# Attention kernel: scores four tiles ahead of the value products instead of three, with five places for the probabilities

## The chip, the cores and the metric

The kernel runs on one core of a Trainium2 chip. The metric is the time of one execution on the device, in microseconds; lower is better. The kernel before was timed three times: 3194.61, 3206.21 and 3212.68 us, median 3206.21 us.

## What is computed

The reference normalises `x` (2 batches of 2048 tokens, 1024 channels) by groups of 32 channels and adds to it the result of a masked attention with 16 heads of 64 elements. Eight heads look back (`LB`), eight look ahead (`LA`).

```python
q, k, v = (einsum('bnd,hed->bhne', xf, W) for W in (Wq, Wk, Wv))
s = einsum('bhqe,bhke->bhqk', q, k) / sqrt(64)
s = where(mask, s, finfo.min)            # i >= j (LB) or i <= j (LA)
o = einsum('bhqk,bhke->bhqe', softmax(s), v)
...
o = concatenate([o_lb, o_la], axis=1).reshape(B, T * F, D)
x = x + einsum('bnd,od->bno', o, Wo)
```

## The kernel before, in words

The first part (`project`, about the first 1100 us) makes q, k and v and stores them in memory, each as a high part and a low part in the fp32r format. The second part (`attend`) is the one that the change touches. It runs 32 heads one after the other (2 batches of 8 heads, of 2 kinds), 31 of which have a head before them whose last stage they finish.

A head has 4 stages (a stage is a block of 512 queries) and 40 score tiles of 128 keys by up to 512 queries. The first head kind has tiles 0 to 3 in stage 0, 4 to 11 in stage 1, 12 to 23 in stage 2, 24 to 39 in stage 3. The last four tiles of a stage touch the diagonal: they are 512, 384, 256 and 128 columns wide and get a mask by a third matmul (L1195). All others are 512 wide. The other kind has the same widths.

The order of work is written out by hand in `slots`: a head has 40 slots, and each engine goes through the same list of steps and issues its own part of every step, strictly in that order. Slot t holds, in this order: "max" of unit t+23 (a product of scores only to find row maxima: PE L1164 into one of three `turning` banks, read by DVE at L1085, with a mask at L1079 where it touches the diagonal); "scores" of tile t+`AHEAD`; then, in some slots only, "diagonal" and "shift" (below), "invert", "spread" and "divide" of a stage, "leave", "round high/low", "project" and "add"; and last "values" of tile t. Numbers of 40 and above are the next head's.

What the steps are:

- scores(n): PE multiplies q and k into one of two score banks (L1192, L1195, L1197). ACT then takes the exponential twice, into `probs` (L1011) and rounded into `p_high` (L1015). The low part `p_low` = `probs` - `p_high` is one subtraction (L878), by POOL for tiles with n % 4 of 0, 1 or 2 and by DVE where n % 4 is 3. On DVE the step scores(n) issues the subtraction of tile n-1.
- values(t): PE multiplies v with `p_high` twice and with `p_low` once (L1211, L1213, L1215) into an accumulation bank.
- diagonal(s), shift(s): DVE makes a matrix `diagonal` from the row maxima of stage s (L889), PE turns it into a row (L1174), ACT copies it (L1003) to a row of q that the scores of stage s need. diagonal(2) stands in slot 4 and shift(2) in slot 6; diagonal(3) in 17 and shift(3) in 19.
- leave(3) of the head before stands in slot 0 (ACT copies the accumulated stage to `acc_s`, L1023), and its invert, spread and divide in slots 1, 2 and 3 (DVE: L1112 and L1114, L1119, and the two halves of `o_full` at L1133). divide(1) stands in slot 16.
- round high (ACT, L1035, slots 4 and 5) and round low (DVE, `o_low`, L1139, slots 6 and 7) split the finished head for its output product, "project" (PE, L1229, from slot 9 on).

Of the kernel before, what the change touches and what calls it, by code (L numbers as in the profile page):

```python
# [9 lines left out]
ALU = mybir.AluOpType  # L10
# [592 lines left out]
STAGES = T // NQ  # L603
S_TILES = 40
M_UNITS = 40
AHEAD = 3
M_AHEAD = 23
PAIRS = G_HEADS // 2
RR = T // 16
# [101 lines left out]
def attend(nc, x_res, wo, qk_h, qk_l, v_h, v_l, out):  # L711
    with ExitStack() as ctx:
        def sb(name, shape, dt=F32):
            return ctx.enter_context(nc.sbuf_tensor(name, shape, dt))
# [10 lines left out]

        VC = 3 * E + 1
        v = sb("v", [P, 2, TOK, VC], F32R)
        probs = sb("probs", [P, 4, NQ])
        p_high = sb("p_high", [P, 4, NQ], F32R)
        p_low = sb("p_low", [P, 4, NQ], F32R)  # L730
        acc_s = sb("acc_s", [P, NQ])
        inv_c = sb("inv_c", [E, NQ // 32])
        inv = sb("inv", [E, NQ])
# [13 lines left out]
        def bank(name):  # L747
            return ctx.enter_context(nc.psum_tensor(name, [P, NQ], F32))

        scores = [bank(f"scores{n}") for n in range(2)]  # L750
        turning = [bank(f"turning{n}") for n in range(3)]
        acc = [bank(f"acc{n}") for n in range(2)]
        rows_bank = bank("rows")

# [75 lines left out]
        taken_by = list(places)  # L830

        def turn_bank(step, i, p, n):
            return turning[places[step, 2 * i + p, n] % 3]

        def wait_turn(eng, step, i, p, n):

            place = places[step, 2 * i + p, n]
            if place >= 3:
                before, head, unit = taken_by[place - 3]
                if before == "max":  # L840
                    eng.wait_ge(max_read, head * M_UNITS + unit + 1)
                else:
                    eng.wait_ge(shift_ready, head * STAGES + unit + 1)

        def count(i, p, per_head, n):

            return i * (2 * per_head) + (p * per_head + n)

        def taken(members, n):

# [21 lines left out]
        def low_part(eng, done, kind, i, p, n):  # L872

            part = slice(0, score_tile(kind, n % S_TILES)[5])
            wait_high(eng, i, p, n)

            reached(eng, weighed, count(i, p, S_TILES, n - 3))
            eng.tensor_tensor(p_low[:, n % 4, part], probs[:, n % 4, part],  # L878
                              p_high[:, n % 4, part].bitcast(F32), ALU.subtract).then_inc(done, 1)

        def first_head(i, p):
            return isinstance(i, int) and (i, p) == (0, 0)
# [113 lines left out]
        @block.scalar  # L996
        def _(act):
            def do(step, kind, i, p, n):
                if step == "shift":

                    act.wait_ge(row_ready, count(i, p, STAGES, n + 1))
                    qb = n if kind == LB else STAGES - 1 - n
                    nc.scalar.activation(q2[E:E + 1, p, qb * NQ:(qb + 1) * NQ],  # L1003
                                         turn_bank("shift", i, p, n)[E:E + 1, :],
                                         ACT.Copy).then_inc(shift_ready, 1)
                elif step == "scores":
                    cols = score_tile(kind, n)[5]
                    act.wait_ge(scored, count(i, p, S_TILES, n + 1))

                    wait_low(act, i, p, n - 4)  # L1010
                    nc.scalar.activation(probs[:, n % 4, 0:cols], scores[n % 2][:, 0:cols], ACT.Exp,  # L1011
                                         scale=SCALE).then_inc(exp_done, 1)
                    if n % 4 in HIGH_ACT:
                        reached(act, weighed, count(i, p, S_TILES, n - 3))
                        nc.scalar.activation(p_high[:, n % 4, 0:cols], scores[n % 2][:, 0:cols], ACT.Exp,  # L1015
                                             scale=SCALE).then_inc(high_act, 1)
                elif step == "leave":


                    tiles = -1 if n == 3 else 2 * (n + 1) * (n + 2) - 1  # L1020
                    act.wait_ge(weighed, count(i, p, S_TILES, tiles + 1))
                    reached(act, o_ready, count(i, p, STAGES, -1 if n == 3 else n))
                    nc.scalar.activation(acc_s[:, :].rearrange("p (a j r) -> p a j r", a=2, j=JP),  # L1023
                                         acc[n % 2][:, :].rearrange("p (r j a) -> p a j r", j=JP, a=2),
                                         ACT.Copy).then_inc(acc_copied, 1)
                elif step == "weights":
                    act.wait_ge(wo_loaded[n % 2], 16 * (n // 2 + 1))
                    nc.scalar.activation(wo_h[:, n // 2, (n % 2) * NQ:(n % 2 + 1) * NQ], res[:, n % 2, :],
                                         ACT.Copy).then_inc(wo_high, 1)
                elif step == "round high":  # L1030
                    act.wait_ge(o_ready, count(i, p, STAGES, 0))

                    reached(act, projected, count(i, p, 2, -2))
                    js = slice(n * JP // 2, (n + 1) * JP // 2)
                    nc.scalar.activation(o_high[:, js, :], o_full[:, js, :], ACT.Copy).then_inc(o_high_ready, 1)  # L1035

            heads(act, do)

        @block.vector
        def _(dve):  # L1040
# [16 lines left out]
            def both_parts(kind, i, p, n):  # L1057

                if n % 4 in HIGH_DVE:
                    cols = score_tile(kind, n % S_TILES)[5]  # L1060
                    dve.wait_ge(exp_done, count(i, p, S_TILES, n + 1))

                    reached(dve, weighed, count(i, p, S_TILES, n - 3))
                    nc.vector.tensor_copy(p_high[:, n % 4, 0:cols],
                                          probs[:, n % 4, 0:cols]).then_inc(high_dve, 1)
                if n % 4 in LOW_DVE:
                    low_part(dve, low_dve, kind, i, p, n)

# [83 lines left out]
        def _(pe):  # L1152
            pe.wait_ge(consts, 5)

            def do(step, kind, i, p, n):
# [20 lines left out]
                elif step == "scores":  # L1176
# [5 lines left out]

                        pe.wait_ge(shift_ready, count(i, p, STAGES, s + 1))

                    if (n - 2) % 4 in HIGH_ACT:
                        wait_one(pe, high_act, HIGH_ACT, i, p, n - 2)
                    else:
                        reached(pe, exp_done, count(i, p, S_TILES, n - 1))
                    keys = slice(j * P, (j + 1) * P)
                    queries = slice(qb * NQ + col, qb * NQ + col + cols)  # L1190
                    to = scores[n % 2]
                    nc.tensor.matmul(to[:, 0:cols], k1[:, p, keys], q1[:, p, queries], start=True, stop=False)  # L1192
                    if square is not None:

# [4 lines left out]
                elif step == "values":  # L1199
                    s, at, _, j, col, cols, _ = score_tile(kind, n)  # L1200
                    first, final = at == 0, at == 4 * (s + 1) - 1
                    if n == 0:

                        pe.wait_ge(v_loaded[p], 32 * (i + 1))
                    if first:

                        reached(pe, acc_copied, count(i, p, STAGES, s - 1))
                    wait_low(pe, i, p, n)
                    high, low = p_high[:, n % 4, 0:cols], p_low[:, n % 4, 0:cols]
                    sums = acc[s % 2]  # L1210
                    nc.tensor.matmul(sums[:, col:col + cols], v[:, p, j, 0:P], high, start=first, stop=False,  # L1211
                                     skip_group_check=True)
                    nc.tensor.matmul(sums[0:E + 1, col:col + cols], v[:, p, j, P:VC], high, start=False,  # L1213
                                     stop=False, skip_group_check=True)
                    nc.tensor.matmul(sums[:, col:col + cols], v[:, p, j, 0:P], low, start=False, stop=final,  # L1215
                                     skip_group_check=True).then_inc(weighed, 1)
                elif step == "project":
                    half, piece = n // 12, n % 12
                    if n == 0:
                        pe.wait_ge(o_low_ready, count(i, p, 2, 0))  # L1220
                    if piece == 0:

                        reached(pe, added, count(i, p, 2, half - 2))
                    cols = slice(half * NQ, (half + 1) * NQ)
                    products = [(j, o, w) for j in range(JP)
                                for o, w in ((o_high, wo_h), (o_high, wo_l), (o_low, wo_h))]
                    for k in range(piece * 2, piece * 2 + 2):
                        j, o, w = products[k]
                        last = nc.tensor.matmul(rows_bank[:, :], o[:, j, :], w[:, j, cols],  # L1229
                                                start=(k == 0), stop=(k == 23))  # L1230
                    if piece == 11:
                        last.then_inc(projected, 1)
# [43 lines left out]
```

## Time and profile before

| | |
|---|---|
| median of three runs | 3206.21 us (3194.61 to 3212.68) |
| the profiled execution: time, span | 3198.2 us, 3196.4 us |
| PE busy | 3094.5 us, 97% of the span |
| DVE busy | 1947.2 us, 61% |
| ACT busy | 1600.9 us, 50% |
| POOL busy | 1271.4 us, 40% |

The busy share is a mean over two very different parts: the projections, in which DVE, ACT and POOL do little, and the attention, in which they are busy most of the time. Ends of matmuls are modelled, so starts are the better guide on PE.

### The profile page before, as it was taken

The numbers are of one execution on the slowest core, as the hardware profiler recorded it, in microseconds if no ns is written. First come the engines' busy times: TensorE is split into PE (matmuls) and PEld (weight loads), VectorE is DVE, ScalarE is ACT, GpSimd is POOL, SyncE is SP. The second block draws the span as 40 slices with busy tenths as digits, with TensorE's granted clock in tenths as the row PEclk, the third lists the DMA queues.
The fourth block names the chain that finished last, engine by engine and source line by source line (L and its number), as shares of the span: only waits on it lengthen the run. The fifth ranks groups of instructions, "written<-read, shape, count | busy, mean of one in ns | idle before, by whom it ended". The sixth has DMA issues, their size and how long they took to land.

```text
span 3196.4 us, 42508 instructions
## 1 busy us (share of the span) xinstructions
PE 3094.5 (97%) x14500; PEld 2512.7 (79%) x14500; DVE 1947.2 (61%) x3574; ACT 1600.9 (50%) x3188; POOL 1271.4 (40%) x1004
## 2 busy tenths in 40 slices
PE   6999999999999779999999999999999999999998
PEld 4788888888888658787878787888888788878886
DVE  6222212411121188887787788778877887788874
ACT  4210212211121056766666666666666766676665
POOL 4000001100000145656565556555655555565554
PEclk9999999999999979999999999999999999999999
DMA  3546734633533553533353334324433443344330
GB/s 129 174 128 156 210 125 119 197 122 102 139 119 98 116 113 82 109 78 72 80 106 77 69 86 101 79 67 92 100 73 67 98 94 73 70 101 88 73 73 20
DMA packets 352199, 325.50 MB, mean 102 GB/s; under 512 B 276225, under 2 KB 276225, under 8 KB 339713
## 3 DMA queue, kind: packets, MB, share of 16 engines
q1 hardware_dynamic: 352000, 323.02, 40.8%
q8 instruction: 105, 1.72, 0.2%
q14 instruction: 94, 0.76, 0.1%
HBM read 205.52 MB, written 117.44 MB: 101 GB/s over the span
## 4 chain that ended last, share of the span: by engine, by line
PE 56%; DVE 8%; issue 1%; DMA 0%; ACT 0%; SPq 0%; POOL 0%; DVEq 0%; ACTq 0%
PE rows L1229 12%; PE scores L1197 7%; PE acc L1211 7%; PE acc L1215 7%; PE turning L1164 7%; PE acc L1213 7%; PE scores L1192 7%; DVE o_full L1133 2%; DVE part_max L1085 2%; PE turning L1174 1%; PE scores L1195 1%; DVE diagonal L889 1%; DVE inv L1112 1%; DVE inv L1119 1%; DVE p_low L878 0%
## 5 line engine op out<-in xcount | busy, mean ns | idle before, releaser
L878 POOL TENSOR_TENSOR p_low<-probs,p_high 128x512 fp32r<-128x512 f32 (+2 forms) x960 | 1198.9, 1260 | 854.0 <-ACT p_high L1015 558.5
L1011 ACT ACTIVATE probs<-scores 128x512 f32<-128x512 f32 (+3 forms) x1280 | 684.5, 535 | 589.9 <-PE scores L1197 574.2
L1085 DVE TENSOR_REDUCE part_max<-turning 128x1 f32<-128x512 f32 (+3 forms) x1280 | 766.1, 603 | 213.2 <-PE turning L1164 190.1
L1015 ACT ACTIVATE p_high<-scores 128x512 fp32r<-128x512 f32 (+3 forms) x1280 | 679.8, 531 | 0.0
L418 DVE TENSOR_TENSOR stage_l<-proj,stage_h 128x512 fp32r<-128x512 f32 x192 | 132.1, 690 | 698.4 <-ACT stage_h L410 670.2
L410 ACT ACTIVATE stage_h<-proj 128x512 fp32r<-128x512 f32 x192 | 114.7, 599 | 829.5 <-PE proj L341 443.7
L1164 PE MATMUL turning<-k,q 128*128 128x512 f32 (+3 forms) x1280 | 472.0, 371 | 18.5 <-DMA k<-qk_l 17.3
L1197 PE MATMUL scores<-q,k 128*128 128x512 f32 (+3 forms) x1280 | 488.5, 382 | 0.0
L1192 PE MATMUL scores<-q,k 128*128 128x512 f32 (+3 forms) x1280 | 470.2, 367 | 1.2 <-ACT p_high L1015 1.1
L1211 PE MATMUL acc<-p_high,v 128*128 128x512 f32 (+3 forms) x1280 | 466.3, 364 | 5.2 <-DVE p_low L878 5.0
L1215 PE MATMUL acc<-p_low,v 128*128 128x512 f32 (+3 forms) x1280 | 468.3, 366 | 0.0
L1213 PE MATMUL acc<-p_high,v 128*65 128x512 f32 (+3 forms) x1280 | 462.0, 361 | 0.0
L341 PE MATMUL proj<-xh,wh 128*128 128x512 f32 x896 | 349.7, 390 | 4.4 <-DVE wl L383 4.4
L341 PE MATMUL proj<-xl,wh 128*128 128x512 f32 x896 | 349.5, 390 | 0.0
L341 PE MATMUL proj<-xh,wl 128*128 128x512 f32 x896 | 349.4, 390 | 0.0
L1215 PEld LDWEIGHTS acc<-p_low,v 128*128 128x128 f32 x1280 | 241.5, 189 | 91.3 <-issue 1.3
L1164 PEld LDWEIGHTS turning<-k,q 128*128 128x128 f32 x1280 | 244.1, 191 | 63.8 <-issue 17.7
L1211 PEld LDWEIGHTS acc<-p_high,v 128*128 128x128 f32 x1280 | 242.3, 189 | 49.3 <-DVE p_low L878 5.9
L1192 PEld LDWEIGHTS scores<-q,k 128*128 128x128 f32 x1280 | 242.2, 189 | 42.3 <-ACT p_high L1015 2.5
L1197 PEld LDWEIGHTS scores<-q,k 128*128 128x128 f32 x1280 | 242.4, 189 | 30.6
L260 POOL TENSOR_TENSOR xl<-xs,xh 128x1024 fp32r<-128x1024 f32 x16 | 39.1, 2459 | 524.0 <-ACT xh L464 524.0
L1229 PE MATMUL rows<-wo_h,o_high 128*128 128x512 f32 x512 | 206.2, 403 | 6.7 <-DVE o_low L1139 5.3
(93 smaller groups left out, 4310.6 us busy)
## 6 DMA issues: line engine op xcount, KB each, us to landing
qk_h<-stage_h SPq DMA_DIRECT2D x128, 256.0 KB, 2.5
qk_l<-stage_l SPq DMA_DIRECT2D x128, 256.0 KB, 3.0
q<-qk_h SPq DMA_DIRECT2D x64, 512.0 KB, 6.2
k<-qk_h SPq DMA_DIRECT2D x64, 512.0 KB, 7.9
xs<-xT SPq DMA_DIRECT2D x40, 512.0 KB, 4.7
w_raw<-wqk SPq DMA_DIRECT2D x32, 512.0 KB, 4.0
v_h<-stage_h SPq DMA_DIRECT2D x64, 256.0 KB, 2.6
v_l<-stage_l SPq DMA_DIRECT2D x64, 256.0 KB, 3.0
```

Of the source, the lines that this page charges most:

```text
L341: last = nc.tensor.matmul(bank[4 * u + q][:, :], w[:, u, c, :], x[:, c, cols], start=(c == 0 and w is wh and x is xh), stop=(c == NC - 1 a ...
L878: eng.tensor_tensor(p_low[:, n % 4, part], probs[:, n % 4, part], p_high[:, n % 4, part].bitcast(F32), ALU.subtract).then_inc(done, 1)
L1011: nc.scalar.activation(probs[:, n % 4, 0:cols], scores[n % 2][:, 0:cols], ACT.Exp, scale=SCALE).then_inc(exp_done, 1)
L1015: nc.scalar.activation(p_high[:, n % 4, 0:cols], scores[n % 2][:, 0:cols], ACT.Exp, scale=SCALE).then_inc(high_act, 1)
L1085: nc.vector.tensor_reduce(part_max[:, s % 2, at, m:m + 1], bank_of[:, 0:cols], AX.X, ALU.max).then_inc(max_read, 1)
L1164: nc.tensor.matmul(to[:, 0:cols], q1[:, p, qc * P:(qc + 1) * P], k1[:, p, key:key + cols], start=True, stop=True).then_inc(max_scored, 1)
L1192: nc.tensor.matmul(to[:, 0:cols], k1[:, p, keys], q1[:, p, queries], start=True, stop=False)
L1197: nc.tensor.matmul(to[:, 0:cols], k2[:, p, keys], q2[:, p, queries], start=False, stop=True).then_inc(scored, 1)
L1211: nc.tensor.matmul(sums[:, col:col + cols], v[:, p, j, 0:P], high, start=first, stop=False, skip_group_check=True)
L1213: nc.tensor.matmul(sums[0:E + 1, col:col + cols], v[:, p, j, P:VC], high, start=False, stop=False, skip_group_check=True)
L1215: nc.tensor.matmul(sums[:, col:col + cols], v[:, p, j, 0:P], low, start=False, stop=final, skip_group_check=True).then_inc(weighed, 1)
L1229: last = nc.tensor.matmul(rows_bank[:, :], o[:, j, :], w[:, j, cols], start=(k == 0), stop=(k == 23))
```

## The change

Scores are issued four tiles ahead of the values of the same slot, and the buffers `probs`, `p_high` and `p_low` have five places. There are still two score banks and three turning banks; their numbers have names now. The wait of PE before scores(n) is for the same event as before (`p_high` of tile n-2), written with a helper. Line numbers behind the constants are 4 to 7 higher.

```diff
-AHEAD = 3
+AHEAD = 4
+
+P_PLACES = 5
+SCORE_BANKS = 2
+TURN_BANKS = 3
...
-        probs = sb("probs", [P, 4, NQ])
-        p_high = sb("p_high", [P, 4, NQ], F32R)
-        p_low = sb("p_low", [P, 4, NQ], F32R)
+        probs = sb("probs", [P, P_PLACES, NQ])
+        p_high = sb("p_high", [P, P_PLACES, NQ], F32R)
+        p_low = sb("p_low", [P, P_PLACES, NQ], F32R)
...
-            reached(eng, weighed, count(i, p, S_TILES, n - 3))
-            eng.tensor_tensor(p_low[:, n % 4, part], probs[:, n % 4, part],
-                              p_high[:, n % 4, part].bitcast(F32), ALU.subtract).then_inc(done, 1)
+            reached(eng, weighed, count(i, p, S_TILES, n - P_PLACES + 1))
+            eng.tensor_tensor(p_low[:, n % P_PLACES, part], probs[:, n % P_PLACES, part],
+                              p_high[:, n % P_PLACES, part].bitcast(F32), ALU.subtract).then_inc(done, 1)
...
-                    wait_low(act, i, p, n - 4)
+                    wait_low(act, i, p, n - P_PLACES)
...
-                    if (n - 2) % 4 in HIGH_ACT:
-                        wait_one(pe, high_act, HIGH_ACT, i, p, n - 2)
-                    else:
-                        reached(pe, exp_done, count(i, p, S_TILES, n - 1))
+                    wait_high(pe, i, p, n - SCORE_BANKS)
...
-                    to = scores[n % 2]
+                    to = score_bank(i, p, n)
```

On DVE, at the start of the second head, the order before was this, from the row maxima of unit 23 (slot 0) to the rounding in slot 6. `p_low` 128x128 is tile 3, `p_low` 128x512 is tile 7; the `part_max` with a masked `turning` ahead of it is unit 27, in slot 4.

```order
L878 TENSOR_TENSOR p_low<-probs,p_high 128x128
L1112 STREAM_TRANSPOSE inv<-acc_s 64x512
L1114 RECIPROCAL inv_c<-inv 64x16
L1085 TENSOR_REDUCE part_max<-turning 128x1
L1119 STREAM_TRANSPOSE inv<-inv_c 64x512
L1085 TENSOR_REDUCE part_max<-turning 128x1
L1133 TENSOR_TENSOR o_full<-acc_s,inv 64x8x32 x2
L1079 TENSOR_TENSOR turning<-turning,beyond 128x128
L1085 TENSOR_REDUCE part_max<-turning 128x1
L889 TENSOR_TENSOR diagonal<-eye,minus_max 128x512
L1085 TENSOR_REDUCE part_max<-turning 128x1
L878 TENSOR_TENSOR p_low<-probs,p_high 128x512
```

The order now, at the same place (tile 3 stands further ahead, in slot 0):

```order
L1119 STREAM_TRANSPOSE inv<-acc_s 64x512
L1121 RECIPROCAL inv_c<-inv 64x16
L1092 TENSOR_REDUCE part_max<-turning 128x1
L1126 STREAM_TRANSPOSE inv<-inv_c 64x512
L1092 TENSOR_REDUCE part_max<-turning 128x1
L1140 TENSOR_TENSOR o_full<-acc_s,inv 64x8x32 x2
L1086 TENSOR_TENSOR turning<-turning,beyond 128x128
L1092 TENSOR_REDUCE part_max<-turning 128x1
L885 TENSOR_TENSOR p_low<-probs,p_high 128x512
L896 TENSOR_TENSOR diagonal<-eye,minus_max 128x512
L1092 TENSOR_REDUCE part_max<-turning 128x1 x2
```

The subtraction of tile 7 has moved from behind the diagonal of stage 2 to just ahead of it.

On DVE in slots 16 and 17 of the same head the order before was this; `o_full` is that of divide(1), the `p_low` is tile 19, and the `diagonal` is that of stage 3:

```order
L1090 TENSOR_REDUCE minus_max<-part_max 128x4
L1133 TENSOR_TENSOR o_full<-acc_s,inv 64x8x32 x2
L1079 TENSOR_TENSOR turning<-turning,beyond 128x128
L1085 TENSOR_REDUCE part_max<-turning 128x1
L878 TENSOR_TENSOR p_low<-probs,p_high 128x512
L889 TENSOR_TENSOR diagonal<-eye,minus_max 128x512
```

and it is now:

```order
L1097 TENSOR_REDUCE minus_max<-part_max 128x4
L885 TENSOR_TENSOR p_low<-probs,p_high 128x512
L1140 TENSOR_TENSOR o_full<-acc_s,inv 64x8x32 x2
L1086 TENSOR_TENSOR turning<-turning,beyond 128x128
L1092 TENSOR_REDUCE part_max<-turning 128x1
L896 TENSOR_TENSOR diagonal<-eye,minus_max 128x512
```

The subtraction of tile 19 has moved from behind `o_full` to ahead of it.

On ACT around slot 0 the order before was this; the two 128 wide rows are tile 3, the 512 wide ones behind `acc_s` (leave(3)) are tiles 4 and 5:

```order
L1011 ACTIVATE probs<-scores 128x128
L1015 ACTIVATE p_high<-scores 128x128
L1023 ACTIVATE acc_s<-acc 128x512
L1011 ACTIVATE probs<-scores 128x512
L1015 ACTIVATE p_high<-scores 128x512
```

and it is now:

```order
L1018 ACTIVATE probs<-scores 128x128
L1022 ACTIVATE p_high<-scores 128x128
L1018 ACTIVATE probs<-scores 128x512
L1022 ACTIVATE p_high<-scores 128x512
L1030 ACTIVATE acc_s<-acc 128x512
```

Both exponentials of tile 4 have moved ahead of the copy to `acc_s`. In the same way every exponential, and every subtraction on POOL behind it, stands one slot earlier against leave, divide, shift and values.

## Rows read from the trace of the kernel before

**Rows 1.** Stretch: its length, busy PE, PEld, DVE, ACT, POOL, clock, DMA.

```profile
1216.70:3121.00 1904.30, 1884.83 (x9243) 1527.77 (x9242) 1534.36 (x2942) 1299.72 (x2702) 1123.41 (x901) 1.00 0.38 83
```

**Rows 2.** Waits in 1200 to 3150 us: total, times, longest.

```profile
PE turning L1174 <- DVE diagonal L889: 19.6, 31, 0.7
PEld rows L1229 <- DVE o_low L1139: 14.0, 31, 0.5
```

**Rows 3.** Waits of PE over the whole span: total, times, longest.

```profile
PE acc L1211 <- DVE p_low L878: 5.0, 2, 3.9
```

**Rows 4.** Timeline of PE, slots 0 to 9: start, duration, work.

```profile
1592.48 0.22 PE L1192 MATMUL scores<-q,k 128*128 128x128 f32 x1
...
1592.76 0.45 PE L1211 MATMUL acc<-p_high,v 128*128 128x512 f32 x1
...
1593.98 0.40 PE L1197 MATMUL scores<-q,k 128*128 128x512 f32 x1
1594.22 0.34 PE L1211 MATMUL acc<-p_high,v 128*128 128x384 f32 x1
...
1596.73 0.28 PE L1164 MATMUL turning<-k,q 128*128 128x128 f32 x1
...
1600.02 0.39 PE L1197 MATMUL scores<-q,k 128*128 128x384 f32 x1
1601.04 0.49 PE L1174 MATMUL turning<-diagonal,v 128*128 128x512 f32 x1 [0.63 <-DVE diagonal L889]
...
1604.96 0.39 PE L1197 MATMUL scores<-q,k 128*128 128x512 f32 x1
1605.37 0.50 PE L1229 MATMUL rows<-wo_h,o_high 128*128 128x512 f32 x1
```

**Rows 5.** Timeline of ACT, slots 0 to 5.

```profile
1593.29 0.60 ACT L1023 ACTIVATE acc_s<-acc 128x512 f32<-128x512 f32 x1
1594.42 0.60 ACT L1011 ACTIVATE probs<-scores 128x512 f32<-128x512 f32 x1 [0.52 <-PE scores L1197]
...
1599.88 0.63 ACT L1035 ACTIVATE o_high<-o_full 128x512 fp32r<-128x512 f32 x1 [1.12 <-DVE o_full L1133]
1600.42 0.58 ACT L1011 ACTIVATE probs<-scores 128x512 f32<-128x512 f32 x1
```

**Rows 6.** Timeline of DVE, slots 1 to 5.

```profile
1594.56 0.28 DVE L878 TENSOR_TENSOR p_low<-probs,p_high 128x128 fp32r<-128x128 f32 x1
1594.87 0.71 DVE L1112 STREAM_TRANSPOSE inv<-acc_s 64x512 f32<-64x512 f32 x1
...
1597.52 2.33 DVE L1133 TENSOR_TENSOR o_full<-acc_s,inv 64x256 f32<-64x256 f32 x2
...
1600.30 0.68 DVE L889 TENSOR_TENSOR diagonal<-eye,minus_max 128x512 fp32r<-128x512 f32 x1
...
1601.50 0.68 DVE L878 TENSOR_TENSOR p_low<-probs,p_high 128x512 fp32r<-128x512 f32 x1
```

**Rows 7.** Timeline of POOL, tiles 4 to 6 and 8 to 10.

```profile
1595.58 3.99 POOL L878 TENSOR_TENSOR p_low<-probs,p_high 128x512 fp32r<-128x512 f32 x3 [1.44 <-ACT p_high L1015]
1601.57 4.34 POOL L878 TENSOR_TENSOR p_low<-probs,p_high 128x512 fp32r<-128x512 f32 x3 [1.99 <-ACT p_high L1015]
```

**Rows 8.** DVE and POOL together (slot 11) and DVE alone (slot 16).

```profile
1609.46 2.16 DVE L1133 TENSOR_TENSOR o_full<-acc_s,inv 64x256 f32<-64x256 f32 x2
...
1610.04 1.29 POOL L878 TENSOR_TENSOR p_low<-probs,p_high 128x512 fp32r<-128x512 f32 x1 [0.24 <-ACT p_high L1015]
...
1618.37 0.84 DVE L1133 TENSOR_TENSOR o_full<-acc_s,inv 64x256 f32<-64x256 f32 x2
```

**Rows 9.** DVE, POOL and PE around diagonal(3) and shift(3), slots 17 to 19.

```profile
1620.25 0.69 DVE L889 TENSOR_TENSOR diagonal<-eye,minus_max 128x512 fp32r<-128x512 f32 x1
...
1620.69 1.40 POOL L878 TENSOR_TENSOR p_low<-probs,p_high 128x512 fp32r<-128x512 f32 x1 [2.42 <-PE acc L1215]
...
1622.74 0.39 PE L1174 MATMUL turning<-diagonal,v 128*128 128x512 f32 x1
```

More of the change, by code:

```diff
@@ L748, in bank @@
             return ctx.enter_context(nc.psum_tensor(name, [P, NQ], F32))
-        scores = [bank(f"scores{n}") for n in range(2)]
-        turning = [bank(f"turning{n}") for n in range(3)]
+        scores = [bank(f"scores{n}") for n in range(SCORE_BANKS)]
+        turning = [bank(f"turning{n}") for n in range(TURN_BANKS)]
         acc = [bank(f"acc{n}") for n in range(2)]
@@ L832, in turn_bank @@
         def turn_bank(step, i, p, n):
-            return turning[places[step, 2 * i + p, n] % 3]
+            return turning[places[step, 2 * i + p, n] % TURN_BANKS]
         def wait_turn(eng, step, i, p, n):
             place = places[step, 2 * i + p, n]
-            if place >= 3:
-                before, head, unit = taken_by[place - 3]
+            if place >= TURN_BANKS:
+                before, head, unit = taken_by[place - TURN_BANKS]
                 if before == "max":
@@ L847, in count, with score_bank @@
             return i * (2 * per_head) + (p * per_head + n)
+        def score_bank(i, p, n):
+            return scores[count(i, p, S_TILES, n) % SCORE_BANKS]
         def taken(members, n):
@@ L1008, in do @@
                     act.wait_ge(scored, count(i, p, S_TILES, n + 1))
-                    wait_low(act, i, p, n - 4)
-                    nc.scalar.activation(probs[:, n % 4, 0:cols], scores[n % 2][:, 0:cols], ACT.Exp,
+                    wait_low(act, i, p, n - P_PLACES)
+                    nc.scalar.activation(probs[:, n % P_PLACES, 0:cols], score_bank(i, p, n)[:, 0:cols], ACT.Exp,
                                          scale=SCALE).then_inc(exp_done, 1)
                     if n % 4 in HIGH_ACT:
-                        reached(act, weighed, count(i, p, S_TILES, n - 3))
-                        nc.scalar.activation(p_high[:, n % 4, 0:cols], scores[n % 2][:, 0:cols], ACT.Exp,
+                        reached(act, weighed, count(i, p, S_TILES, n - P_PLACES + 1))
+                        nc.scalar.activation(p_high[:, n % P_PLACES, 0:cols], score_bank(i, p, n)[:, 0:cols], ACT.Exp,
                                              scale=SCALE).then_inc(high_act, 1)
@@ L1061, in both_parts @@
                     dve.wait_ge(exp_done, count(i, p, S_TILES, n + 1))
-                    reached(dve, weighed, count(i, p, S_TILES, n - 3))
-                    nc.vector.tensor_copy(p_high[:, n % 4, 0:cols],
-                                          probs[:, n % 4, 0:cols]).then_inc(high_dve, 1)
+                    reached(dve, weighed, count(i, p, S_TILES, n - P_PLACES + 1))
+                    nc.vector.tensor_copy(p_high[:, n % P_PLACES, 0:cols],
+                                          probs[:, n % P_PLACES, 0:cols]).then_inc(high_dve, 1)
                 if n % 4 in LOW_DVE:
@@ L1208, in do @@
                     wait_low(pe, i, p, n)
-                    high, low = p_high[:, n % 4, 0:cols], p_low[:, n % 4, 0:cols]
+                    high, low = p_high[:, n % P_PLACES, 0:cols], p_low[:, n % P_PLACES, 0:cols]
                     sums = acc[s % 2]
```

## The prediction

> **What bounds the kernel now.** I read the busy time by stretches first. From 1216.7 to 3121.0 us, 30 heads of attention (1904.30 / 30 = 63.48 us each), PE is busy for 1884.83 us and the clock is 1.00 of full speed, its 2.4 GHz level [rows 1]. The stretch is bound by PE; it loses 19.5 us there, 0.65 us per head, and nothing else that the change touches can be gained. The list of waits says whose fault that is: PE waits 31 times for the `diagonal` of DVE, 19.6 us in all, and its weight loads 31 times for `o_low`, 14.0 us in all [rows 2]. Both come once a head. The wait that a longer lead of the scores would be expected to shorten, values for a `p_low`, is 5.0 us in two pieces in the whole span [rows 3]. So three tiles of lead already cover exponential and subtraction, and a fourth has almost nothing to cover. What the change can do lies in what it moves.
>
> The timeline then shows the once-a-head place. PE issues the last matmul of slot 6's scores at 1600.02 and shift(2) only at 1601.04, behind a gap of 0.63 [rows 4], right after `diagonal` ends at 1600.30 + 0.68 = 1600.98 [rows 6]. DVE runs without a gap from `inv` (1594.87) through `o_full` (1597.52, 2.33 long) to that diagonal. The second place is the output product in slot 9: 0.41 us from start to start (1604.96 to 1605.37) where 0.23 is usual, so 0.18 lost [rows 4].
>
> The 2.33 us of `o_full` are the key. In slot 16 the same pair takes 0.84 [rows 8]. In slots 3 and 11 POOL is subtracting at the same time (from 1595.58 for 3.99 us; from 1610.04 for 1.29) and the pair takes 2.33 and 2.16 [rows 6 to 8]. I read this as follows: a DVE instruction with two inputs in SBUF (`o_full`, `diagonal`, `p_low`, `o_low`) and a POOL subtraction don't run together. The one that comes second stands until the first is through, and of two DVE halves in a row POOL gets in between, if it was queued even a little ahead of the second. In numbers: a DVE half is free to start about 0.15 us before POOL's recorded end. In slot 3 POOL ends at 1595.58 + 3.99 = 1599.57 and the second half, about 0.42 long when free, ends at 1597.52 + 2.33 = 1599.85: it started at 1599.43.
>
> The Trainium skill, page "SBUF — State Buffer", on the engine-side ports, says the same more strictly: the second port pair of VectorE is shared with GpSimd, held exclusively for the whole instruction by whichever starts first, and a VectorE instruction with two SBUF inputs contends for it. A split of bandwidth would let me price a collision by the overlap only; by that rule, with which the rows here agree, the price jumps with the order of arrival.
>
> **The change, part by part.** Five places instead of four remove waits that don't bind: both orders give the same condition against the values of the slot before, and PE's wait before scores(n) is for tile n-2 as before. Cost 0 from either side. The number of instructions is the same. In the order of each engine, exponentials and POOL subtractions move one slot ahead of leave, divide and shift, and DVE's subtraction of tile 7 moves ahead of diagonal(2). I replay slots 0 to 9 of one head from the rows.
>
> 1. PE in slot 0 has scores(4) instead of scores(3): two 512 wide matmuls at 0.24 from start to start (1593.98 to 1594.22) against 0.28 for the three narrow ones (1592.48 to 1592.76), so slots 1 to 4 start 0.19 later [rows 4]. At slot 6 the sum of what was moved in (tile 10) and out (tile 3) is only +0.07: PE would be free for shift(2) at 0.07 later than before.
> 2. ACT does exp of tile 4 before leave(3). The last matmul of scores(4) now starts at 1592.48 + 0.23 = 1592.71; ACT follows 0.44 later (1593.98 to 1594.42), so exp at 1593.15, the rounded one at 1593.65, leave(3) at about 1594.17 to 1594.77 [rows 4, 5]. `inv` on DVE started at 1594.87, and tile 3's 0.28 us subtraction is only moved ahead of it: DVE starts its run at the same time as before. A change of 0, with 0.1 us of room; if leave came later, DVE would be later by as much.
> 3. POOL gets tile 4 at about 1594.3 instead of 1595.58, 5 at 1595.83 and 6 at 1597.08, until 1598.38 (1.3 us each) [rows 7]. `o_full` starts at 1597.52 as before, its first half waits until about 1598.23 and ends at 1598.65. Tile 7 is not POOL's, and tile 8's exponentials end about 1598.96 (PE's slot 4 starts at 1596.73 + 0.19, ACT follows), so POOL comes again at 1599.03, and the second half runs free: `o_full` ends at about 1599.09 instead of 1599.85. DVE gains 0.76.
> 4. DVE then does unit 27 and reaches the moved subtraction of tile 7 at 1599.54. POOL has held the port since 1599.05 with tile 8 and holds it to about 1600.2. So tile 7 runs 1600.2 to 1600.8. That is the cost of 0.60 (1600.90 to 1601.50 is such a step) plus a wait of 0.65.
> 5. ACT rounds `o_full` 0.03 after its end (1599.88 against 1599.85), then needs 0.54 to the next exponential [rows 5], of tile 9 (384 wide), and another 0.37 + 0.50: POOL is queued with tile 9 at about 1600.60. Diagonal(2) starts at about 1600.80. POOL was first, by 0.2 us, and goes first: about 1.0 us for 384 columns. Diagonal(2) is free at 1601.64 and ends at 1602.32, instead of 1600.98: 1.34 later.
> 6. PE itself comes 0.07 later, so its wait grows by 1.27. In slot 9 it is then late enough that `o_low` is ready, and the 0.18 lost there come back. Net 1.09 us per head, for 31 heads: 34 us.
>
> Two unknown terms. If tile 9 comes behind the diagonal (step 5 misses by 0.2 us), diagonal(2) ends at 1601.49: 0.51 - 0.07 - 0.18 = 0.26 per head, 8 us. That is the low bound of this place. The other is at slot 16, where DVE now subtracts tile 19 just before `o_full`. Before, POOL was idle there until 1620.69 and everything ran free, diagonal(3) ending at 1620.25 + 0.69 = 1620.94, 1.8 us ahead of PE (1622.74) [rows 9]. Now POOL's tile 20 comes a slot (1.8 us) earlier, at about 1618.9, just ahead of the first half at 1618.97, and costs 1.15; tile 21 comes at about 1620.4, and the second half at 1620.49. If POOL is first there too, DVE loses about 0.9 more, diagonal(3) is held by tile 22, ends at about 1623.1, and PE waits about 0.6 to 0.7 per head: 32 x 0.7 = 22 us. If not, diagonal(3) ends at 1622.5, just in time, and it costs 0. The margin of 0.1 us is below what this replay resolves; I take 0 and keep 22 for the range. Diagonal(0) and diagonal(1) keep their room in the same replay. Startup: at most the 5.0 us of [rows 3] can be gained; I take 0.
>
> The sum: the profiled execution took 3198.2 us (span 3196.4), 8 us below the median of three. 3198.2 + 34 = 3232; on the median, 3206 + 34 = 3240. Measurements of this kernel spread over 18 us, so about 0.5% (16 us) is what they can tell from no change. I forecast 3240.
>
> **The rivals.**
>
> A, both places lose: 34 + 22 = 56 us, 3254 to 3262. For it: the rows show that POOL got in between two halves with a lead of hundredths in slot 11 (1610.04, in the middle of the pair that began at 1609.46 [rows 8]). Against: it needs a second race to be lost.
>
> B, diagonal(2) escapes tile 9: +8 us, 3206 to 3214, which nobody could tell from no change. It needs POOL's tile 9 to be 0.2 us later than I work out, or DVE to be that much earlier. The case that the change does nothing at all, since the lead was already long enough, has the same time and is counted here.
>
> C, faster: `o_full` loses both collisions. POOL's tiles 4 to 6 now start 1.3 us earlier, and if they were through by 1597.6, `o_full` would end at 1598.4, tile 7 would be subtracted before tile 8 reaches POOL (1599.03 by step 3), and diagonal(2) would end near 1600.2, before PE needs it. Then both losses of today go: 0.63 + 0.18 = 0.81 per head, 25 us, 3173 to 3181. The point from which it decides is POOL's third subtraction ending 0.75 us earlier than in step 3; against it, ACT gets tile 6 from PE only in slot 2.
>
> **How the numbers follow.** The forecast has 0.38, A 0.28, B 0.22, C 0.08; 0.04 is left for others. The time is that of the forecast. The range leaves out C and the top of A: 3202 to 3264. B lies inside it, at the low end. For the likeliest case alone it is 3228 to 3246. Faster by over 0.5%: C and a little of the rest, 0.11. Within 0.5%: B and a little, 0.24. Slower: the forecast and A, 0.65.
>
> **What the profile after would show.** Step 2: `inv` still begins 0.1 us behind the end of `acc_s`. Step 3: POOL's run of three begins about 1.3 us earlier against `inv`, and `o_full` of slot 3 takes about 1.6 us instead of 2.33. Step 4: `p_low` of tile 7 on DVE recorded as about 1.3 instead of 0.68. Step 5: diagonal(2) recorded as about 1.5 long with POOL's 384 wide tile inside it. Step 6: the wait of PE for `diagonal` near 1.9 per head, some 58 us over 31 heads instead of 19.6, and the wait for `o_low` gone. Rival A: twice as many waits for `diagonal`, 62 instead of 31. What would make it wrong: a diagonal(2) of 0.68 us (rival B), or a DVE subtraction that is not held by POOL at all.

## The result, and the profile after

The changed kernel took 3233.31 us (median of four runs, 3231.79 to 3241.36), the kernel before 3203.12 us (median of four, 3194.61 to 3212.68). These two medians differ by 30 us. The ratio on record, which is not the quotient of the two medians (that is 1.0094), is 1.0114, with a 95% interval of 1.0096 to 1.0131: slower by 31 to 42 us. The forecast was +34 us, to 3240.

The profiled execution: 3232.87 us, span 3231.1 us (before 3196.4). First the stretch of [rows 1] again, from just ahead of head 1's shift(2) on. It ends 5 us short of 30 full heads and holds 29 of PE's once-a-head waits whole. The columns are length, busy PE, PEld, DVE, ACT, POOL, then clock and DMA:

```profile
1213.70:3155.00 1941.30, 1887.57 (x9224) 1538.41 (x9225) 1582.51 (x2935) 1294.32 (x2691) 1123.22 (x898) 0.99 0.36 81
```

PE is idle for 53.7 us now instead of 19.5, and the clock, 1.00 before, is 0.99. The waits of PE from 1200 to 3180 us, which answer to [rows 2]:

```profile
PEld turning L1181 <- DVE diagonal L896: 63.4, 31, 2.1
PE turning L1181 <- DVE diagonal L896: 57.2, 31, 1.9
```

57.2 us in 31 waits is 1.85 us each, where 19.6 stood. The wait for `o_low` is gone from the list. So is the wait of values for `p_low` [rows 3]. The place in one head, on DVE, against [rows 6]:

```profile
1598.79 1.58 DVE L1140 TENSOR_TENSOR o_full<-acc_s,inv 64x256 f32<-64x256 f32 x2
1600.30 0.28 DVE L1086 TENSOR_TENSOR turning<-turning,beyond 128x128 f32<-128x128 f32 x1
1600.62 0.29 DVE L1092 TENSOR_REDUCE part_max<-turning 128x1 f32<-128x128 f32 x1
1600.83 1.33 DVE L885 TENSOR_TENSOR p_low<-probs,p_high 128x512 fp32r<-128x512 f32 x1
1602.08 1.49 DVE L896 TENSOR_TENSOR diagonal<-eye,minus_max 128x512 fp32r<-128x512 f32 x1
```

POOL beside it, against [rows 7] (tile 8, then tile 9, which is 384 wide):

```profile
1600.31 1.29 POOL L885 TENSOR_TENSOR p_low<-probs,p_high 128x512 fp32r<-128x512 f32 x1 [0.65 <-ACT p_high L1022]
1601.88 1.14 POOL L885 TENSOR_TENSOR p_low<-probs,p_high 128x384 fp32r<-128x384 f32 x1 [0.27 <-ACT p_high L1022]
```

and PE:

```profile
1601.43 0.33 PE L1201 MATMUL scores<-q,k 128*128 128x256 f32 x1
1603.62 0.50 PE L1181 MATMUL turning<-diagonal,v 128*128 128x512 f32 x1 [1.85 <-DVE diagonal L896]
...
1607.65 0.40 PE L1201 MATMUL scores<-q,k 128*128 128x512 f32 x1
1607.88 0.40 PE L1233 MATMUL rows<-wo_h,o_high 128*128 128x512 f32 x1
```

`o_full` is down to 1.58 us from 2.33. Tile 7's subtraction stands until POOL has done with tile 8, and takes 1.33 instead of 0.68. POOL's tile 9 arrives at 1601.88, 0.20 us ahead of the diagonal's start at 1602.08, and the diagonal takes 1.49 instead of 0.68. The output product follows without a gap (0.23 us after the last scores).

One thing in the trace was not in the prediction. Here are five of the shift(2), with the two matmuls behind the one at 1473.16:

```profile
1213.89 0.67 PE L1181 MATMUL turning<-diagonal,v 128*128 128x512 f32 x1 [1.85 <-DVE diagonal L896]
...
1408.72 0.50 PE L1181 MATMUL turning<-diagonal,v 128*128 128x512 f32 x1 [1.86 <-DVE diagonal L896]
...
1473.16 0.55 PE L1181 MATMUL turning<-diagonal,v 128*128 128x512 f32 x1 [1.85 <-DVE diagonal L896]
1473.51 0.63 PE L1215 MATMUL acc<-p_high,v 128*128 128x512 f32 x1
1473.93 0.63 PE L1217 MATMUL acc<-p_high,v 128*65 128x512 f32 x1
...
1539.16 0.50 PE L1181 MATMUL turning<-diagonal,v 128*128 128x512 f32 x1 [1.85 <-DVE diagonal L896]
...
3160.21 0.50 PE L1181 MATMUL turning<-diagonal,v 128*128 128x512 f32 x1 [1.84 <-DVE diagonal L896]
```

From 1408.72 to 1473.16 a head takes 64.44 us, from 1473.16 to 1539.16 it takes 66.00. After the wait that ends at 1473.16, 512 wide matmuls start 0.42 us apart instead of 0.23. The granted clock by stretches says why (same columns as above):

```profile
1408.80:1412.00 3.20, 3.20 (x16) 2.57 (x17) 3.17 (x7) 1.74 (x5) 0.45 (x1) 1.00 1.02 207
1473.17:1476.50 3.33, 3.33 (x10) 2.60 (x11) 2.78 (x5) 1.10 (x4) 0.53 (x1) 0.54 1.05 217
1476.60:1480.00 3.40, 3.40 (x17) 2.73 (x17) 2.30 (x6) 2.21 (x5) 1.02 (x1) 0.96 0.54 140
```

In 8 of the 30 heads the clock falls from its 2.4 GHz level to the 1.2 GHz one right behind the 1.85 us wait, for some 3.4 us, and that head is 1.55 us longer. In the trace of the kernel before it never does in this part.

**The sum, from the trace.** From head 1's shift(2) to the last one the kernel before needs 3124.15 - 1220.18 = 1903.97 us for 30 heads (63.47 each), in these rows of before:

```profile
1220.18 0.50 PE L1174 MATMUL turning<-diagonal,v 128*128 128x512 f32 x1 [0.63 <-DVE diagonal L889]
...
3124.15 0.50 PE L1174 MATMUL turning<-diagonal,v 128*128 128x512 f32 x1 [0.63 <-DVE diagonal L889]
```

The kernel after needs 3160.21 - 1213.89 = 1946.32, so 42.4 more: 30 x 0.98 = 29.4 for the wait, and the other 13 for the 8 heads with the low clock. The part ahead of head 1's shift(2) is 6.3 us shorter (1220.18 - 1213.89). Of these, 4.5 arise before the first shift of the first head (1121.1 against 1116.6), where the projections' waits differ from run to run: in the traces of all eleven kernels that shift stands between 1116.6 and 1127.1. The part behind the last shift(2) is 1.4 us shorter (72.3 and 70.9); why was not looked into. Together 42.4 - 6.3 - 1.4 = 34.7 us, the difference of the two spans.

### The profile page after: what moved, and what is told of

Same layout as the page of the kernel before. It is cut to its first block, busy times and chain, and to the rows that moved or that the text cites. A ratio compares the mean times of both kernels' runs of the same rounds, so it can differ in the third digit from the quotient of the medians.

```text
span 3231.1 us, 42506 instructions
## 1 busy us (share of the span) xinstructions
PE 3099.2 (96%) x14500; PEld 2524.9 (78%) x14500; DVE 1992.6 (62%) x3574; ACT 1600.2 (50%) x3188; POOL 1275.4 (39%) x1004
## 4 chain that ended last, share of the span: by engine, by line
PE 56%; DVE 9%; issue 0%; DMA 0%; ACT 0%; SPq 0%; DVEq 0%
PE rows L1233 11%; PE scores L1201 7%; PE acc L1215 7%; PE acc L1219 7%; PE acc L1217 7%; PE turning L1171 7%; PE scores L1196 7%; DVE part_max L1092 2%; DVE o_full L1140 2%; DVE p_low L885 2%; DVE diagonal L896 1%; PE turning L1181 1%; PE scores L1199 1%; DVE inv L1119 1%; DVE inv L1126 1%
## 5 line engine op out<-in xcount | busy, mean ns | idle before, releaser
L1171 PEld LDWEIGHTS turning<-k,q 128*128 128x128 f32 x1280 | 245.6, 192 | 67.7 <-issue 17.6
L1140 DVE TENSOR_TENSOR o_full<-acc_s,inv 64x256 f32<-64x256 f32 x256 | 216.8, 847 | 1.8
```

Source lines behind the costliest of these rows:

```text
L1171: nc.tensor.matmul(to[:, 0:cols], q1[:, p, qc * P:(qc + 1) * P], k1[:, p, key:key + cols], start=True, stop=True).then_inc(max_scored, 1)
```

## The experiments

"Head" below is the usual distance from one shift(2) to the next in the profiled execution: 63.47 us before, 64.45 after. The times of the kernel before are those of the same chip: 3198.03 for the first four, 3196.29 for the next four, 3198.97 for the last. The ratios are those on record, with their 95% intervals; like the one above they are not the quotients of the medians given (for tile7_back that would be 0.9938, for tile7_ahead_old 1.0053), so differences of 0.2% between experiments should not be read from them. Each kernel has one trace.

### places_only: five places, three tiles of lead

```diff
-AHEAD = 4
+AHEAD = 3
```

> Five places, but scores three tiles ahead as before (the places alone). My theory (all of the change lies in what the fourth tile of lead moves): the condition of every wait on a place gets looser and none of them was binding, so the time is that of the kernel before, 3198 to 3206 us, with 31 waits of PE for `diagonal` of 0.6 us. A rival by which the longer time comes from the places (other addresses of `probs`, `p_high` and `p_low`) expects about 3233 us, as with the whole change.

3200.18 us, ratio 0.9994 (0.9978 to 1.0009); head 63.47, PE waits 19.6 us for `diagonal`. The places cost and bring nothing that these runs can tell. The wait of values for `p_low` in the first head is here as in the kernel before, and in no kernel with four tiles of lead:

```profile
PE acc L1215 <- DVE p_low L885: 3.9, 1, 3.9
```

### tile7_ahead_old: the kernel before with tile 7's subtraction ahead of diagonal(2)

```diff
                 if step == "diagonal":
+                    if n == 2:
+                        both_parts(kind, i, p, 7)
                     put_diagonal(dve, i, p, n)
...
-                    if n or p or not isinstance(i, int) or i:
+                    if (n or p or not isinstance(i, int) or i) and n != 8:
                         both_parts(kind, i, p, n - 1)
```

> The kernel before, with one move: DVE subtracts tile 7 just ahead of diagonal(2). ACT and POOL keep the old order, so POOL is idle there. My theory: the move alone costs its 0.60 us, PE waits 1.2 us per head instead of 0.6, 0.18 of it come back at the output product, and the time is 3211 to 3217 us; the rest of the measured change comes only with the collision with POOL. The rival, that the move is the whole cost whatever POOL does, expects 3230 us or more. The clock of TensorE should not drop once every few heads as it does with the change, if it takes the longer wait to make it drop.

3214.88 us, ratio 1.0041 (1.0023 to 1.0058). On DVE:

```profile
1665.61 2.32 DVE L1135 TENSOR_TENSOR o_full<-acc_s,inv 64x256 f32<-64x256 f32 x2
...
1668.37 0.68 DVE L878 TENSOR_TENSOR p_low<-probs,p_high 128x512 fp32r<-128x512 f32 x1
1668.97 0.68 DVE L889 TENSOR_TENSOR diagonal<-eye,minus_max 128x512 fp32r<-128x512 f32 x1
```

No collision, PE waits 1.23 us (38.2 in 31), and the head is 63.78: +0.31. The wait is 0.60 us longer, so 0.29 came back at the output product (the wait for `o_low` is gone here too). The move alone is a third of the cost per head. The clock never falls in these heads.

### tile7_back: the whole change, tile 7's subtraction behind diagonal(2) again

```diff
-                    if n or p or not isinstance(i, int) or i:
+                    if (n or p or not isinstance(i, int) or i) and n != 8:
                         both_parts(kind, i, p, n - 1)
+                    if n == 9:
+                        both_parts(kind, i, p, 7)
```

> The whole change, but on DVE the subtraction of tile 7 is issued behind diagonal(2) again, after the next row maximum, as before. My theory: o_full of slot 3 is still about 0.7 us shorter, diagonal(2) reaches the port while POOL has tile 8 and ends about 0.1 us earlier than in the kernel before; PE waits about 0.5 us per head, no clock drops in between, and the time is 3190 to 3203 us. The rival, that exponentials and POOL subtractions one slot earlier are the cost by themselves, expects 3225 us or more.

3178.27 us, ratio 0.9915 (0.9896 to 0.9934), faster than both and below what I expected. `diagonal` is recorded as 1.33 us (it waits for tile 8), PE waits 13.8 us in 31 (0.45 each), the wait for `o_low` is gone, and the head is 63.03: -0.44, 14 us over 31 heads. Of the 0.44, 0.18 is the shorter wait for `diagonal`; the rest comes with the wait for `o_low` that is gone. What is left of the 20 us is the first head: 67.7 us to the next shift(2), against 73.3 before. My range had neither. That the whole sign turns on one DVE instruction's place is shown here: the earlier exponentials are a gain, and the moved subtraction costs more than they bring.

### tile9_narrow: POOL's tile 9 only one column wide

```diff
-            part = slice(0, score_tile(kind, n % S_TILES)[5])
+            part = slice(0, 1 if n == 9 else score_tile(kind, n % S_TILES)[5])
```

> The whole change, but POOL subtracts only the first column of tile 9 in each head (the other columns of its low part are left out, so the output is less exact); everything else is issued as with the change. My theory (POOL's tile 9 is first at the port by 0.2 us and holds diagonal(2) up): `diagonal` is recorded as 0.68 to 0.9 us instead of 1.48, PE waits 1.1 to 1.3 us per head instead of 1.9, the drops of the clock after every fourth head go, and the time is 3203 to 3212 us. The rival, that POOL has no part in it and diagonal(2) is slow for another reason, expects 3230 us or more.

3196.19 us, ratio 0.9988 (0.9972 to 1.0004):

```profile
1661.80 1.28 DVE L885 TENSOR_TENSOR p_low<-probs,p_high 128x512 fp32r<-128x512 f32 x1
1663.01 0.68 DVE L896 TENSOR_TENSOR diagonal<-eye,minus_max 128x512 fp32r<-128x512 f32 x1
```

The diagonal is back at 0.68, PE waits 1.05 us (32.4 in 31), the drops of the clock are gone, the head is 63.65. So POOL's tile 9 is worth 64.45 - 63.65 = 0.80 us per head, and 12 us or so through the clock. The time lies 7 us below my range; the larger part of that is the first head, 5.0 us shorter than before (68.3 against 73.3).

### tiles8_9_narrow: tile 8 as well

```diff
-            part = slice(0, score_tile(kind, n % S_TILES)[5])
+            part = slice(0, 1 if n in (8, 9) and not first_head(i, p) else score_tile(kind, n % S_TILES)[5])
```

> The whole change, but POOL subtracts only the first column of tiles 8 and 9 (in all heads but the first; the other columns of their low parts are left out). My theory: in slots 3 and 4 nothing holds DVE any more but tiles 4 to 6; `p_low` of tile 7 is recorded as 0.68 us instead of 1.33, diagonal(2) as 0.68, PE waits 0.4 to 0.5 us per head, a head takes 63.1 to 63.3 us and the kernel 3180 to 3192 us, faster than the kernel before although tile 7 is still ahead of diagonal(2). The rival, that tile 7's subtraction is slow for a reason of its own, expects 3196 us as with tile 9 alone.

3176.79 us, ratio 0.9936 (0.9913 to 0.9958):

```profile
1658.66 1.60 DVE L1140 TENSOR_TENSOR o_full<-acc_s,inv 64x256 f32<-64x256 f32 x2
...
1660.71 0.68 DVE L885 TENSOR_TENSOR p_low<-probs,p_high 128x512 fp32r<-128x512 f32 x1
1661.31 0.68 DVE L896 TENSOR_TENSOR diagonal<-eye,minus_max 128x512 fp32r<-128x512 f32 x1
```

Tile 7 is back at 0.68 too, the head is 63.01, and tile 8 was worth another 0.64 us. The rival, a tile 7 that is slow for a reason of its own, is out. `o_full` keeps 1.60 beside tiles 4 to 6. Head and time both lie just below what I expected (63.1 us and 3180 us).

### diag_slot5_old: the kernel before with a wait as long as the change's

```diff
-DIAGONAL_SLOT = {2: 4, 3: 17, 0: 22, 1: 30}
+DIAGONAL_SLOT = {2: 5, 3: 17, 0: 22, 1: 30}
```

> The kernel before with diagonal(2) in slot 5 instead of 4, so behind one row maximum and tile 7's subtraction (two steps of 0.60 us), just before POOL starts tile 8. My theory: no collision (diagonal(2) recorded as 0.68), but PE waits 1.8 to 1.9 us per head, as long as with the change. If the length of the wait is what makes the clock of TensorE drop, some heads take 1.5 us more than the others here too, and the time is 3230 to 3245 us. The rival, that the drops come with the fourth tile of lead or the collision, expects heads of one length, 64.4 to 64.6 us, and 3228 us.

3242.03 us, ratio 1.0137 (1.0112 to 1.0161). The diagonal is 0.68, nothing collides, PE waits 1.83 us. Heads are 64.4 us long, but 9 of the last 30 are 66.0. The shift(2) of one of the long heads, and that of the next:

```profile
1747.33 0.61 PE L1174 MATMUL turning<-diagonal,v 128*128 128x512 f32 x1 [1.82 <-DVE diagonal L889]
...
1813.26 0.49 PE L1174 MATMUL turning<-diagonal,v 128*128 128x512 f32 x1 [1.84 <-DVE diagonal L889]
```

and the clock behind each (columns as above):

```profile
1747.30:1750.60 3.30, 3.27 (x10) 2.48 (x11) 2.57 (x4) 1.42 (x4) 2.51 (x2) 0.54 1.01 206
1812.90:1816.20 3.30, 2.94 (x16) 2.45 (x17) 3.30 (x5) 2.61 (x8) 3.26 (x3) 1.00 0.97 201
```

The drops come with the long wait, without a fourth tile of lead and without a collision. Both counts, 8 and 9, are from one execution each. What the kernel before does outside its trace is open: among its 25 executions on one chip, the one of 3194.32 us has a mean granted clock of 0.990 and the one of 3212.16 us 0.987.

### diag_slot0: the whole change, diagonal(2) in slot 0

```diff
-DIAGONAL_SLOT = {2: 4, 3: 17, 0: 22, 1: 30}
+DIAGONAL_SLOT = {2: 0, 3: 17, 0: 22, 1: 30}
```

> The whole change, and diagonal(2) in slot 0, behind the row maximum of unit 23 and ahead of leave(3)'s division. My theory: it is ready 8 us before PE needs it, PE's wait for it is 0, and DVE still has `o_low` ready before slot 9, since o_full keeps the shorter time of the change: a head takes 62.2 to 62.6 us, the kernel 3150 to 3168 us. The rival: DVE's sum of work up to `o_low` is the real limit, the wait turns up in front of the output product in slot 9 instead, and the time is 3180 us or more.

3171.25 us, ratio 0.9917 (0.9894 to 0.9939); the head is 62.75. The wait for `diagonal` is gone, but a new one took part of its place: weight loads of PE wait for a turning bank, because tile 7, still held by tile 8, delays DVE's row maximum of unit 28.

```profile
PEld turning L1171 <- DVE part_max L1092: 20.4, 33, 2.7
```

Tile 7 on DVE:

```profile
1722.32 1.26 DVE L885 TENSOR_TENSOR p_low<-probs,p_high 128x512 fp32r<-128x512 f32 x1
```

I had not expected it; the time lies 3 us above my range and the head 0.15 above. The rival's wait at the output product did not appear.

### diag_slot0_tile7_back: both

The edits of tile7_back and diag_slot0 together.

> As the one with diagonal(2) in slot 0, and tile 7's subtraction one row maximum later. My theory: where the diagonal is out of the way the place of tile 7 does not matter, so the same 3150 to 3168 us within 4 us of the other. A rival by which tile 7 costs its 0.6 us wherever it stands expects 15 us or more between the two.

3159.25 us, ratio 0.9880 (0.9858 to 0.9903), the fastest version: 1.2% below the kernel before. The head is 62.36. The two differ by 12 us, not by under 4: where tile 7 stands does matter, and the wait for unit 28's bank, 20.4 us in 33 pieces in diag_slot0, is down to one of 0.3. The rival's 15 us or more is not reached either. On DVE tile 7 runs free:

```profile
1715.50 1.09 DVE L1142 TENSOR_TENSOR o_full<-acc_s,inv 64x256 f32<-64x256 f32 x2
...
1717.63 0.68 DVE L885 TENSOR_TENSOR p_low<-probs,p_high 128x512 fp32r<-128x512 f32 x1
```

### diag_slot0_old: the kernel before with diagonal(2) in slot 0

The same line as in diag_slot0, on the kernel before.

> The kernel before (three tiles of lead, four places) with diagonal(2) in slot 0 instead of slot 4. My theory: the wait for `diagonal` goes, but DVE's run up to `o_low` is as long as before, o_full still takes 2.3 us beside POOL's tiles 4 to 6, so PE gets to a turning bank or to the output product 0.8 to 1.0 us too early and waits there: a head takes 63.2 to 63.5 us and the kernel 3185 to 3202 us. The lead of four tiles is then what makes the earlier diagonal pay. The rival, that the diagonal's place gives the gain whatever the lead, expects 62.3 to 62.8 us per head and 3160 to 3180 us.

3191.30 us, ratio 0.9977 (0.9962 to 0.9992); the head is 63.25, -0.22. PE's waits in 31 heads:

```profile
PEld rows L1229 <- DVE o_low L1139: 12.6, 31, 0.4
PE turning L1174 <- DVE part_max L1085: 11.7, 31, 0.4
```

The wait moves to a bank and stays at the output product. But `o_full`, which I expected at 2.3 us, took 1.93, and both halves of `o_low` met POOL:

```profile
1726.61 1.93 DVE L1133 TENSOR_TENSOR o_full<-acc_s,inv 64x256 f32<-64x256 f32 x2
...
1730.79 1.31 DVE L1139 TENSOR_TENSOR o_low<-o_full,o_high 128x512 fp32r<-128x512 f32 x1
...
1732.62 0.90 DVE L1139 TENSOR_TENSOR o_low<-o_full,o_high 128x512 fp32r<-128x512 f32 x1
```

In diag_slot0 the same three take 1.09, 1.01 and 0.68. The earlier diagonal gains 0.22 us per head with three tiles of lead and 0.67 with four (63.03 in tile7_back, 62.36 in diag_slot0_tile7_back, with tile 7 at the same place). That these longer DVE instructions are what keeps the gain small with three is argued from their durations; no run tests it by itself.

## Why the prediction was right, and where it was off

**Steps 1 to 3** held. `o_full` in slot 3 took 1.58 us where about 1.6 was forecast, its first half held by tile 6 (1.15 long) and the second free. In every second head the first half is held for less (0.84), which the replay of one head could not show; tile 7 (1.29 to 1.33) and the diagonal (1.48) come out nearly alike there.

**Step 4** held: tile 7 took 1.33 us (forecast about 1.3), and tiles8_9_narrow shows that POOL's tile 8 is the cause.

**Step 5**, the race, held: tile 9 was 0.20 us ahead, as forecast, and the diagonal took 1.49 (forecast about 1.5). tile9_narrow shows the cause. Rival B, where the diagonal escapes, is what that kernel plays through: 0.18 us more per head than before, where B had 0.26.

**Step 6**: the wait grew to 1.85 us (forecast 1.9) and the wait for `o_low` went. Net 0.98 us per head against 1.09: a little too much, 30 us instead of 34 over 31 heads. About half of the difference is the wait itself; the rest is the output product, where the prediction gave back 0.18 and about 0.24 came back (1.22 more wait for 0.98 more head; 0.29 in tile7_ahead_old).

**What the sum lacked** is the clock. The prediction priced a wait by its length alone. The wait of 1.85 us also makes the clock fall in 8 of 30 heads, 13 us in all. This term was missing, and it is a third of what the wait costs. diag_slot5_old, which has the long wait but neither the lead nor the collision, has the same drops, and no kernel whose waits there are 1.25 us or less has any in these heads. What decides in which head the clock falls stays open.

**Startup** was taken at 0 with a bound of 5.0. The first head, from its shift(2) to the next, takes 67.3 to 69.1 us in the six kernels with four tiles of lead and 73.3 to 76.2 in the five with three; in the changed kernel it is 69.1 against 73.3, though it already ends with one of the 31 long waits. The wait of values for `p_low` is gone there, and the clock is less often at its low level (0.93 of full speed in the mean, 0.88 before). From its shift(0) to its shift(2), on the other hand, the changed kernel is 2.4 us longer:

```profile
1116.64:1144.84 28.20, 25.20 (x76) 17.13 (x76) 19.13 (x41) 11.58 (x23) 8.03 (x7) 0.60 1.02 200
1121.13:1146.90 25.77, 22.63 (x72) 14.88 (x73) 19.49 (x40) 10.64 (x21) 7.21 (x7) 0.68 1.10 215
```

The first line is after, the second before. This is the clock (0.60 and 0.68) and not the lead: in diag_slot0_old, with three tiles of lead, the stretch is as slow (27.7 us, clock 0.60), and in tiles8_9_narrow, with four, as fast (26.1 us, 0.69).

**The balance.** The prediction's sum was 34 us and the two spans differ by 34.7, but this agreement is partly luck. The missing clock term is +13. Against it stand 3.6 us by which step 6 was too high (34 against 30.4), 4.5 ahead of the first shift, 2.8 in the first head (its gain of 4.2 and the 1.0 of the wait in it, less the 2.4) and 1.4 at the end. The 4.5 and the 2.4 differ from run to run whatever the lead. The total was closer than its parts.

**Slot 16**, the second race (rival A), was replayed wrongly in its first half. I had POOL's tile 20 ahead of the first half of `o_full` by 0.07 us and the half held. In the trace POOL's start is recorded 0.01 us ahead, and it is POOL that is held (1.59 us instead of 1.29), while the half runs free (0.41):

```profile
1621.35 1.59 POOL L885 TENSOR_TENSOR p_low<-probs,p_high 128x512 fp32r<-128x512 f32 x1 [2.51 <-PE acc L1219]
...
1621.36 1.85 DVE L1140 TENSOR_TENSOR o_full<-acc_s,inv 64x256 f32<-64x256 f32 x2
...
1623.67 0.98 DVE L896 TENSOR_TENSOR diagonal<-eye,minus_max 128x512 fp32r<-128x512 f32 x1
...
1624.96 0.45 PE L1181 MATMUL turning<-diagonal,v 128*128 128x512 f32 x1
```

The second half is held by tile 20 (1.43) and the diagonal a little by tile 21 (0.98 instead of 0.69). So it ends at 1624.65, 0.31 us ahead of PE's shift. It was 1.8 us ahead before [rows 9]. Rival A did not come, but its room is nearly used up.

Rival C, a gain by DVE escaping POOL, did not happen in the changed kernel. Taking tiles 8 and 9 from POOL gives 3176.79 us, near the 3173 to 3181 I had for C, though by other collisions than those C named.

The Trainium skill, page "SBUF — State Buffer", section "Who interferes with whom", says that a VectorE instruction with two SBUF inputs contends with a GpSimd instruction that reads SBUF. The kernels with narrow tiles agree with it: the DVE instruction that came second lost 0.65 to 0.81 us (0.68 to 1.33 and 1.49), and lost nothing when POOL's tile was one column wide.

## What to carry to other kernels

More lead for a producer shifts everything that the producer's engines do against the work written at fixed slots; look first at what the moved instructions now stand in front of on an engine that runs without gaps. Where VectorE works on two SBUF inputs beside GpSimd, price each meeting by what is left of the other's instruction, not by a share, and find out who arrives first. Price a wait of TensorE of nearly 2 us higher than its length, since the matmuls behind it may run at half the clock: here waits of 1.85 us cost another 0.4 us each in the mean.

## What the runs showed of the hardware that was not expected

The clock fell behind waits of 1.81 to 1.86 us of TensorE in 8 of 30 heads of one kernel and 9 of 30 of the other, and behind none of those of about 1.23, 1.05, 0.63 and 0.45 us in heads that were otherwise alike (one trace each). Each drop lasted about 3.4 us and cost 1.55 us. Why only every third or fourth of equal waits is followed by one is not settled by these runs.

The order in which DVE and POOL get the port is settled by differences of hundredths of a microsecond: POOL, recorded 0.06 us ahead of the second half of `o_full` in slot 11 of the kernel before, went first (the half took 1.52), and 0.01 us ahead in slot 16 of the changed kernel it did not. And yet it came out the same in head after head: with the change, diagonal(2) took 1.48 or 1.49 us in all 31 heads, and the heads without a drop of the clock are 64.38 to 64.52 us long.
